# A five-step inversion by columns, single load waits, new engine orders and products with an unread result

## The diff under test

The kernel takes the same inputs and gives the same outputs. The inversion is cut into five pieces (inva to inve) that the plan of VectorE places one by one. It works on the transposed triangle and adds block columns, from the last to the first, in a second buffer that holds rows. The chunks of one window (0 and 4) keep one half instead of two equal ones. The four loads that shared one semaphore have one each, and the low-rank part of the base product comes last. The orders of all four engines are new. TensorE gets 13 products of 128x128 ahead of its first piece and 28 more, in eight places of its plan, whose results nobody reads. ScalarE gets one activation of 128x1 at its start. The buffer mixed moves into the region of the map's weights. The orders of ScalarE and GpSimd and part of those of TensorE and VectorE are left out here.

```diff
+        early = sb("early", [P, 1])
...
-        MARGIN, SKEW = HALF - BLK, BLK * HALF + BLK
+        SKEW = BLK * HALF + BLK
         NB = HALF // BLK
-        solve = sb("solve", [P, MARGIN + 2 * NB * SKEW])
+        PITCH = NB * SKEW
+        solve, solved_rows = sb("solve", [P, 2 * PITCH]), sb("solved_rows", [P, 2 * PITCH])
         prod = sb("prod", [P, 2, BLK * (HALF - BLK) * (HALF - BLK)])
...
+        EARLY = 13
...
+            lora 0, y 0, k 0, v 0, q 0, lora 1, fillgram 8, y 1, gates 0, k_tok 0, q 1, k 1, v_tok 0, map 0,
+            map 1, gram 0, map 2, map 3, gates 1, v 1, lora 2, gram 1, y 2, solved 0, fillstate 1, k 2,
+            add_state 0, answer_own 0, v_tok 1, old 1, v 2, answer_state 1, q 2, solved 1, k_tok 1, k_tok 2,
+            lora 3, lora 4, fillgram 3, add_state 1, answer_own 1, fillgram 3, y 3, old 2, fillgram 3, solved 2,
+            fillgram 4, k 3, add_state 2, q 3, answer_state 2, old 3, answer_state 3, v 3, solved 3, gates 2,
+            answer_own 2, v_tok 2, add_state 3, oT 0, gram 2, old 4, y 4, answer_own 3, v 4, solved 4,
...
+            gates 4, z 1, add_state 7, fc0 1, gram 4, old 8, fc1 1, drive0 1, solved 8, oT 2, answer_state 6,
+            answer_own 6, x2 2, answer_state 7, answer_own 7, add_state 8, drive 1, old 9, z_tok 2, k_tok 5,
...
+            solved 9, z 2, fillchain 2, add_state 9, fc1 2, answer_state 8, old 10, oT 3, fc0 2, solved 10,
...
+            conv_k 0, pick 0, conv_q 0, conv_v 0, pair_k 0, turn 0, norm 0, lanes 0, conv_q 1, conv_k 1,
+            v_tok 0, weigh 0, grid 0, inva 0, pair_k 1, invb 0, turn 1, invc 0, invd 0, inve 0, weigh 1, grid 1,
+            conv_v 1, lanes 1, keep 0, inva 1, invb 1, v_tok 1, right 1, invc 1, invd 1, inve 1, keep 1,
+            conv_q 2, sums 0, right 2, conv_v 2, conv_k 2, keep 2, normal 0, pair_k 2, right 3, conv_k 3,
+            turn 2, conv_q 3, keep 3, conv_v 3, weigh 2, v_tok 2, lanes 2, right 4, sums 1, pair_k 3, conv_v 4,
+            keep 4, grid 2, inva 2, turn 3, right 5, invb 2, normal 1, invc 2, keep 5, invd 2, right 6, inve 2,
+            grid 3, conv_q 4, sums 2, conv_k 4, weigh 3, keep 6, pair_k 4, right 7, v_tok 3, lanes 3, inva 3,
...
-            sp.dma_start(AsT[:, :, :], w_as).then_inc(first_loaded, 16)
+            sp.dma_start(AsT[:, :, :], w_as).then_inc(rank_loaded, 16)
             load_x(0)
-            sp.dma_start(col[:, :], columns).then_inc(first_loaded, 16)
-            sp.dma_start(WbaseT[:, :, :], w_base).then_inc(first_loaded, 16)
-            sp.dma_start(BsT[:, :], w_bs).then_inc(first_loaded, 16)
+            sp.dma_start(col[:, :], columns).then_inc(columns_loaded, 16)
+            sp.dma_start(WbaseT[:, :, :], w_base).then_inc(base_loaded, 16)
...
-            pool.memset(solve[:, :], 0.0).then_inc(blank_ready, 1)
-            pool.wait_ge(first_loaded, 64)
+            pool.memset(solve[:, :], 0.0)
+            pool.memset(solved_rows[:, :], 0.0).then_inc(blank_ready, 1)
+            pool.wait_ge(columns_loaded, 16)
             pool.tensor_scalar(cond2[:, :], cond_rows, ALPHA / RANK, None, ALU.mult).then_inc(cond_ready, 1)
...
+                if not both:
+                    if c == 0:
+                        dve.wait_ge(const_loaded, 16)
+                    after(scaled[c])
+                    part = tick(dve.tensor_scalar(lane_scale[:, 0, :], lane_scale[:, 0, :], const["parity"][:, 0:1], None, ALU.mult))
+                    after(part)
+                    scaled[c] = tick(dve.scalar_tensor_tensor(
+                        out=lane_scale[:, 0, :], in0=lane_scale[:, 1, :], scalar=const["parity"][:, 1:2], in1=lane_scale[:, 0, :],
+                        op0=ALU.mult, op1=ALU.add))
...
+            def scale_triangle(c):
+
+                n = halves_of(c)
                 dve.wait_ge(grid_read, c + 1)
                 after(scaled[c])
                 if c == 0:
                     dve.wait_ge(blank_ready, 1)
-                pitch = NB * SKEW
-                whole = solve[:, MARGIN:MARGIN + 2 * pitch].rearrange("p (h y) -> p h y", h=2)
-                flat = whole[:, :, 0:HALF * HALF]
-                cells = flat.rearrange("p h (r s) -> p s h r", s=HALF)
-                grid_used[c] = tick(dve.tensor_tensor(
-                    cells, grid[:, :, :].rearrange("p s (h r) -> p s h r", h=2),
-                    lane_scale[:, :, :].rearrange("p h (u r) -> p u h r", u=1).broadcast_to([P, HALF, 2, HALF]), ALU.mult))
+                turned = cells(solve, c).rearrange("p h (s r) -> p s h r", r=HALF)
+                scale = lane_scale[:, 0:n, :].rearrange("p h (u r) -> p u h r", u=1).broadcast_to([P, HALF, n, HALF])
+                if n == 2:
+                    source = grid[:, :, :].rearrange("p s (h r) -> p s h r", h=2)
+                else:
+                    own = prod[:, 0, 0:HALF * HALF].rearrange("p (s r) -> p s r", r=HALF)
+                    after(tick(dve.tensor_scalar(own, grid[:, :, 0:HALF], const["parity"][:, 0:1], None, ALU.mult)))
+                    after(tick(dve.scalar_tensor_tensor(out=own, in0=grid[:, :, HALF:WIN], scalar=const["parity"][:, 1:2], in1=own,
+                                                        op0=ALU.mult, op1=ALU.add)))
+                    source = own.rearrange("p s (h r) -> p s h r", h=1)
+                grid_used[c] = tick(dve.tensor_tensor(turned, source, scale, ALU.mult))
                 after(grid_used[c])
-                after(tick(dve.tensor_tensor(
-                    flat, flat, const["strict"].rearrange("p (u y) -> p u y", u=1).broadcast_to([P, 2, HALF * HALF]),
-                    ALU.mult)))
-                nb = 2 * NB
-                own = solve[:, MARGIN:MARGIN + nb * SKEW].rearrange("p (k y) -> p k y", k=nb)[:, :, 0:BLK * HALF].rearrange(
-                    "p k (j s) -> p k j s", s=HALF)[:, :, :, 0:BLK]
-                rows = solve[:, 0:nb * SKEW].rearrange("p (k y) -> p k y", k=nb)[:, :, 0:BLK * HALF].rearrange(
-                    "p k (j s) -> p k j s", s=HALF)
-                for i in range(BLK - 1):
-                    shape = [P, nb, BLK - 1 - i, HALF]
-                    tmp = prod[:, 0, 0:nb * (BLK - 1 - i) * HALF].rearrange("p (k j s) -> p k j s", k=nb, s=HALF)
+                flat = cells(solve, c)
+                made[c] = tick(dve.tensor_tensor(
+                    flat, flat, const["strict"].rearrange("p (u y) -> p u y", u=1).broadcast_to([P, n, HALF * HALF]), ALU.mult))
+
+            def invert_diagonal(c):
+
+                nb = halves_of(c) * NB
+                rows = diagonal_blocks(solve, c)
+                own = rows[:, :, :, 0:BLK]
+                after(made[c])
+                for i in range(BLK - 1, 0, -1):
+                    shape = [P, nb, i, HALF]
+                    tmp = prod[:, 0, 0:nb * i * HALF].rearrange("p (k j s) -> p k j s", k=nb, s=HALF)
                     after(tick(dve.tensor_tensor(tmp, rows[:, :, i:i + 1, :].broadcast_to(shape),
-                                                 own[:, :, i + 1:BLK, i:i + 1].broadcast_to(shape), ALU.mult)))
-                    after(tick(dve.tensor_tensor(rows[:, :, i + 1:BLK, :], rows[:, :, i + 1:BLK, :], tmp, ALU.add)))
-                diagonal = solve[:, MARGIN:MARGIN + 2 * pitch].rearrange("p (r y) -> p r y", y=HALF + 1)[:, :, 0:1]
-                done = [tick(dve.memset(diagonal, 1.0))] * 2
-                for k in range(1, NB):
-                    n = BLK * k
-                    shape = [P, BLK, n, n]
-                    made = [0, 0]
-                    cell = [whole[:, h, 0:HALF * HALF].rearrange("p (r s) -> p r s", s=HALF) for h in range(2)]
-                    part = [prod[:, h, 0:BLK * n * n].rearrange("p (r q s) -> p r q s", r=BLK, q=n) for h in range(2)]
-                    for h in range(2):
-                        after(done[h])
-                        made[h] = tick(dve.tensor_tensor(
-                            part[h], cell[h][:, n:n + BLK, 0:n].rearrange("p r (u s) -> p r u s", u=1).broadcast_to(shape),
-                            cell[h][:, 0:n, 0:n].rearrange("p (u s) q -> p u q s", u=1).broadcast_to(shape), ALU.mult))
-                    for h in range(2):
-                        after(made[h])
-                        done[h] = tick(dve.tensor_reduce(cell[h][:, n:n + BLK, 0:n], part[h], AX_X, ALU.add))
-                after(max(done))
+                                                 own[:, :, 0:i, i:i + 1].broadcast_to(shape), ALU.mult)))
+                    made[c] = tick(dve.tensor_tensor(rows[:, :, 0:i, :], rows[:, :, 0:i, :], tmp, ALU.add))
+                    after(made[c])
+                after(tick(dve.tensor_copy(diagonal_blocks(solved_rows, c)[:, :, :, 0:BLK], own.rearrange("p k i j -> p k j i"))))
+                diagonal = solved_rows[:, 0:nb * SKEW].rearrange("p (r y) -> p r y", y=HALF + 1)[:, :, 0:1]
+                made[c] = tick(dve.memset(diagonal, 1.0))
+
+            def invert_column(c, k):
+
+                n = BLK * k
```

(117 more changed lines are left out.)

57 lines of the change are left out of this document (37 added, 20 removed).

## What the kernel has to compute

```python
# x: (32, 256, 256), cond_8: (32, 8), all float32
def cond(x, w):                       # a linear layer with 8 weighted rank-16 parts
    out = einsum('btc,oc->bto', x, W_base) + b_base
    h = einsum('btc,erc->bter', x, As)
    return out + 2.0 * einsum('bter,eor,be->bto', h, Bs, w)

def attn(x):                          # 16 heads of 16
    q, k, v = (silu(short_conv(x @ W.T, taps, 4)) for W, taps in ...)
    beta = sigmoid(x @ Wb.T)
    q, k = l2norm(q), l2norm(k)       # by head
    for t in range(256):              # delta rule
        v_new = (v_t - k_t @ S) * b_t
        S = S + outer(k_t, v_new)
        o_t = (q_t * 16 ** -0.5) @ S
    o = o * rsqrt(mean(o * o) + 1e-6) * o_norm_w
    return o @ Wo.T

def cond2(x, y):                      # a map of its own for each sequence
    w = einsum('bg,got->bot', y, weight * mask)
    return einsum('bnt,bot->bno', x, w) + bias

def ffn(x):
    y = square(relu(x @ W_fc.T)) @ W_proj.T
    # five steps: mem = 0.9 * mem + y - reset; spikes where mem > 1; mean of spikes
    return spikes / 5

x = x + attn(cond(x, cond_8))
x = x + ffn(cond2(x, cond_8))
```

## The kernel as it stood

| what | value |
|---|---|
| time, median of 2 runs | 256.41 us (256.01 to 256.8) |
| the profiled execution's own time | 256.95 us |
| span of its slowest core, core 2 | 255.2 us |
| spans of the other cores | 249.7 to 254.8 us |
| mean granted clock of TensorE, core 2 | 0.929 |
| TensorE matmul busy | 214.6 us, 4480 instructions |
| VectorE busy | 161.3 us, 368 instructions |
| ScalarE, GpSimd busy | 120.2 us, 95.7 us |

### Profiler output for the unedited kernel

One profiled execution on the slowest core, in us unless ns is written; L12 is line 12 of the kernel. 1 busy time (PEld: TensorE's weight loads), 2 busy tenths in 40 slices (PEclk: granted clock), 3 DMA queues, 4 the chain that ended last, 5 costly groups with the idle time before them and its releaser, 6 DMA issues.

```text
span 255.2 us, 10338 instructions; the slowest of 8 cores (249.7 to 255.2 us)
## 1 busy us (share of the span) xinstructions
PE 214.6 (84%) x4480; PEld 191.4 (75%) x4480; DVE 161.3 (63%) x368; ACT 120.2 (47%) x277; POOL 95.7 (38%) x230
## 2 busy tenths in 40 slices
PE   0586996579994989797789999989988979899991
PEld 0485995459893679697688879978978878779891
DVE  0027989995999857799938998849972222130333
ACT  0349658417554467385435635514432724255240
POOL 1007077357734226486049780440041414140100
PEclk9999997958997599999959999997997999999998
DMA  5999400000000000000000000000000000000000
GB/s 105 274 321 325 153 5 0 3 0 6 3 0 0 3 6 3 5 4 3 3 3 23 6 3 4 3 26 3 0 24 23 5 4 3 5 23 0 23 21 21
DMA packets 3932, 9.20 MB, mean 36 GB/s; under 512 B 560, under 2 KB 2224, under 8 KB 3504
## 3 DMA queue, kind: packets, MB, share of 16 engines
q1 hardware_dynamic: 3888, 8.55, 11.1%
HBM read 7.50 MB, written 1.05 MB: 33 GB/s over the span
## 4 chain that ended last, share of the span: by engine, by line
PE 55%; DVE 29%; issue 8%; ACT 3%; DMA 2%; POOL 1%; SPq 1%; DVEq 0%; ACTq 0%
PE banks L1137 9%; PE banks L1127 8%; PE banks L1017 8%; PE banks L927 7%; DVE prod L582 7%; PE banks L1046 5%; DVE solve L587 4%; PE banks L1085 3%; PE banks L1002 3%; DVE acc L455 3%; PE banks L1109 3%; PE banks L981 3%; DVE solve L571 2%; DVE prod L569 2%; PE banks L967 2%
## 5 line engine op out<-in xcount | busy, mean ns | idle before, releaser
L455 DVE SCALAR_TENSOR_TENSOR acc<-pre,col,acc 128x256 f32<-128x256 f32 (+1 forms) x90 | 33.3, 437 | 17.7 <-ACT acc L719 17.3
L927 PE MATMUL banks<-yT,WqkvT 128*128 128x256 f32 (+1 forms) x120 | 31.4, 422 | 8.8 <-DVE gate_tok L467 4.9
L302 POOL TENSOR_SCALAR by_pair<-kq,cst 128x512 f32<-128x512 f32 (+1 forms) x20 | 28.2, 1424 | 21.7 <-ACT kq L744 21.6
L927 PEld LDWEIGHTS banks<-yT,WqkvT 128*128 128x128 f32 x120 | 24.1, 240 | 12.6 <-DVE gate_tok L467 5.3
L1127 PE MATMUL banks<-region,WfcT 128*128 128x128 f32 x256 | 32.3, 283 | 0.0
L1127 PEld LDWEIGHTS banks<-region,WfcT 128*128 128x128 f32 x256 | 30.6, 197 | 0.8 <-issue 0.6
L614 DVE TENSOR_TENSOR state<-banks,cst 128x512 f32<-128x512 f32 x15 | 10.4, 690 | 24.4 <-PE banks L1046 24.0
L582 DVE TENSOR_TENSOR prod<-solve 128x64 f32<-128x64 f32 (+2 forms) x30 | 21.3, 751 | 0.2
L1046 PE MATMUL banks<-update,k_tok 128*128 128x128 f32 x120 | 17.4, 291 | 1.3 <-issue 1.3
L1137 PE MATMUL banks<-region,WprojT 128*128 128x128 f32 x128 | 17.8, 298 | 0.0
L1046 PEld LDWEIGHTS banks<-update,k_tok 128*128 128x128 f32 x120 | 15.8, 204 | 2.6 <-issue 1.8
(11 more groups left out here) (112 smaller groups left out, 448.8 us busy)
## 6 DMA issues: line engine op xcount, KB each, us to landing
region<-w_map SPq DMA_DIRECT2D x1, 2048.0 KB, 13.0
WfcT<-w_fc SPq DMA_DIRECT2D x1, 1024.0 KB, 16.6
WprojT<-w_proj SPq DMA_DIRECT2D x1, 1024.0 KB, 18.9
out<-region SPq DMA_DIRECT2D x8, 128.0 KB, 1.7
WqkvT<-w_qkv SPq DMA_DIRECT2D x3, 256.0 KB, 6.3
xT<-x SPq DMA_DIRECT2D x3, 256.0 KB, 8.2
cst<-consts SPq DMA_DIRECT2D x1, 330.0 KB, 7.2
xT<-x SPq DMA_DIRECT2D x2, 128.0 KB, 5.8
```

Of the source, the lines that this page charges most:

```text
L302: last = eng.tensor_scalar(by_pair[:, 0:n, :, at:at + HALF], kq[:, 0:n, :, i, :], const["pair"][:, pair:pair + 1], None, ALU.mult)
L455: done[a] = tick(dve.scalar_tensor_tensor(out=part, in0=pre[:, c % 2, s, a * B:(a + 1) * B, k:k + n], scalar=taps[:, s, a, k:k + 1], in1=p ...
L927: last = pe.matmul(dst[:, a * cols:(a + 1) * cols], WqkvT[:, "kqv".index(s), k, a * P:(a + 1) * P], yT[:, c % 2, k, 0:cols], start=(k == 0 ...
```

## Timing with the edit

Faster: a run takes 6.3% less time than it did.

| kernel | measured |
|---|---|
| before, median of 10 runs | 257.8 us (255.5 to 261.6) |
| changed, undisturbed runs | 239.7 to 241.7 us |
| ratio of the two | 0.9365, 95% interval 0.9272 to 0.9458 |
| on the 256.41 us of before | 240.1 us (237.7 to 242.5) |

The median over all runs of the changed kernel, 253.1 us, holds many in which some cores had a lower clock than the rest, and is not used. The profiled run took 241.23 us; its slowest core, core 7, spans 239.4 us.

The account below looks back on a forecast made before the run. VectorE's second inverse was taken to bound the start, a busy TensorE the rest: 67 + 149 work + 3 fillers + 12 waits + 5 lost clock + 5 end on VectorE = 241 us. Predicted 242 us, range 235 to 251.

Parts of the forecast that it names:

- forward by about 4 us: Start of the kernel: single load waits and an early activation bring the first projections about 4 us earlier.
- 0.8 us a chunk: VectorE's inversion: stride-one reads shorten products and triangle scaling, against one more copy, saving 0.8 us in each chunk.
- about 3 us less: Inversions of the one-window chunks: one half instead of two copies saves about 3 us in each.
- the second inverse should be out near 67 us: VectorE's second chunk: front, inversion and orders together bring its inverse from 78.8 to near 67 us, 12 us earlier.
- a sum built from there: Whole kernel: 67 us to the second inverse, then 149 + 3 + 12 + 5 + 5, making 241 us.
- The new orders: Before the second inverse: gram 1 and its inversion no longer stand behind a product and conv_q 2, worth 3 us.
- 3 us outside waits: TensorE's 28 unread products: they add 5 to 7 us, mostly in waits, with 3 us outside waits in the sum.
- Clock lost: TensorE behind the second inverse: 5 us still lost to the lower clock.
- the end on VectorE: End of the kernel: 5 us on VectorE, the last term of the sum.
- TensorE's waits: TensorE behind the second inverse: 12 us of waits in the sum.
- its work: TensorE behind the second inverse: 149 us at full clock, including work moved there, plus 3 us of fillers outside waits.
- The forecast's strongest rival: Fillers and later gram 0 hold TensorE's queue, low clock stays, front's gain turns idle: 257 us; no separate chance given.

## Afterwards

### Why the time was forecast rightly, and where the reasons were not

**The measured outcome and its cause.** The kernel went from 256.4 to 240.1 us, and the prediction said 242 within 235 to 251. The main cause is the shorter inversion on VectorE, and the shorter front comes close behind it. With the new front alone (single load waits, the low-rank part last, work ahead) the kernel took 251.8 us, a ratio of 0.9829. With the new inversion alone it took 250.5 us (0.9753), with both, in the old orders, 242.5 us (0.9490), and with everything the ratio was 0.9365. So the inversion is worth 2.5% alone and 3.4% on top of the front (6.3 and 8.7 us), the front 1.7% alone and 2.6% on top of the inversion (4.4 and 6.7 us), and all the rest 1.3% or 3.2 us. The intervals are about 1% to either side and do not rank the first two. The inversion's share is about half the columns and half the second, equal copy that is no longer made in the first and the last chunk: with the copy made again the kernel took 247.9 us.

**The front, "forward by about 4 us": right at the projections and at the end, not in between.** The first chunk's projections started 5.0 us earlier (9.2 for 14.2 us), and 4.4 us reached the end when the front was changed alone. But on the median of the eight cores the second inverse came only 1.4 us earlier (76.0 for 77.4), and with the new inversion in both it came no earlier at all (71.6 with the new front, 71.4 without it), while the kernel was 6.7 us shorter with it. In the old orders TensorE, once early, stopped in the middle of the second chunk's projections (see the last section). So the front's gain did not go through the second inverse as the prediction has it. How it reached the end is not shown. Without the new front the stretch behind the fifth inverse was 74.5 us long on the median core, and 69.2 us with it.

**The inversion, "0.8 us a chunk" and "about 3 us less" for the one-window chunks: the mechanism right, the sizes nearly.** From its first instruction to its last transpose the third inversion took 12.4 instead of 13.3 us, the fourth 11.6 instead of 12.4, the second 11.8 instead of 13.6, the first 11.9 instead of 15.3, the fifth 9.0 instead of 12.4 (all on the new front in the old orders). That is 10.3 us for five (0.5 us of folding the scales ahead of each one-window inversion not counted), where the prediction's sizes make 3 x 0.8 + 2 x 3 = 8.4 us. The first would have been some 2 us shorter still, by estimate, but for one product that took 2.51 us where its like took 0.44 (see the last section). The product of 128x576 went from 1144 to 767 ns on the mean, that of 128x256 from 620 to 440 ns. What changed in them is the step of one input, from 16 elements to 1, and that the two inputs now lie in two buffers; the two changes were not tried apart. The Trainium skill's page "SBUF — State Buffer" (section "Door 1: The DMA port swizzle") says that accesses within a 16-byte line run at full rate and that each step to a new line costs. The trace agrees in the direction: a step of 16 float32 is 64 bytes, and without it the larger product took a third less.

**The step that failed: "the second inverse should be out near 67 us", and a sum built from there.** The milestone was well placed (68.8 us on the slowest core, 66.4 us on the median one), but the end does not hang on it alone. The kernels with the new inversion in the old orders, with and without the new front, had it at 71.6 and 71.4 us on the median core and ended at ratios of 0.9490 and 0.9753. The new orders brought it 7.2 us earlier (64.4 for 71.6 us, without the 28 products), but the third inverse only 0.5 us (113.6 for 114.1), and the profiled execution's end on the median core 0.5 us. With gram 0 ahead of the map products it moved by 3.4 us on the slowest core and by 1.3 us on the median one, too little for the interval of the times to tell anything.

The sum took TensorE as the limit from 79 us on, since it was busy 156.8 of 175 us, and so gave nothing to the third, fourth and fifth inversions. They counted. With only the first and the last inversion made shorter (one copy for two), the median core was 3.4 us ahead at the second inverse, 4.0 at the third and fourth, 7.1 at the fifth and 6.5 at the end, and the ratio fell from 0.9645 to 0.9490. With the whole new inversion on the new front in the old orders it was 4.4, 5.9, 8.3 and 11.6 us ahead from the second inverse to the fifth, and 12.0 at the end, where the five inversions of one core had become 10.3 us shorter together. So there the time that each inversion saved was carried on, the late ones' too. In the old kernel without the new front it was carried to the fifth inverse, 11.9 us earlier on the median core, but only 7.7 us of it to the end. Behind the fifth inverse stand 69.4 to 72.5 us on the slowest core of seven of the kernels, and 79.6 us on that of the inversion without the new front, which had a clock of 0.81 from 160 to 200 us. In the changed kernel, with its new orders, TensorE was busy 49.6 of the 51.4 us between the third and the fifth inverse at full clock, so there it had hardly any idle time left. What the late inversions are worth in these orders was not measured.

**Why a busy TensorE still had time to give.** Part of its busy time was work at the lower clock. On all eight cores, TensorE's busy time from 120 to 160 us was 35.1 to 36.1 of 40 us before, at a granted clock of 0.87 to 0.96, and 38.8 to 39.5 us after, at 1.00. Two of the cores, before and after (sums of matmul, weight load, VectorE, ScalarE, GpSimd, then the clock):

```profile
120.00:160.00 40.00, 36.13 (x952) 32.97 (x942) 32.87 (x74) 18.86 (x47) 19.35 (x51) 0.91 0.02 7
```

```profile
120.00:160.00 40.00, 39.38 (x955) 35.87 (x954) 29.39 (x75) 21.37 (x49) 21.84 (x69) 1.00 0.03 10
```

With the front alone these figures were 35.8 to 37.5 us at 0.87 to 0.96, and with the new inversion added 36.7 to 39.6 us at 0.96 to 1.00. So the shorter inversion took away idle time of TensorE and time at the lower clock together.

One wait does not decide the clock by itself. Ahead of the third unit TensorE stands still for the state, whose eviction VectorE does only after the second inversion. With the front alone all eight cores waited 2.1 to 2.6 us there. The eight products behind the wait took 3.75 us on the slowest core and 1.97 us on another. TensorE's timeline on core 3, then on core 6:

```profile
75.11 0.43 PE L1011 MATMUL banks<-state,k_parity 128*32 128x64 f32 x16 [2.27 <-DVE state L616]
76.51 3.75 PE L936 MATMUL banks<-yT,WqkvT 128*128 128x256 f32 x8 [0.97 <-ACT yT L703]
```

```profile
77.20 0.43 PE L1011 MATMUL banks<-state,k_parity 128*32 128x64 f32 x16 [2.12 <-DVE state L616]
78.60 1.97 PE L936 MATMUL banks<-yT,WqkvT 128*128 128x256 f32 x8 [0.97 <-ACT yT L703]
```

With the new inversion added, six of the eight cores still waited 2.1 us there, and their products took 3.3 to 3.7 us. The ratio of 3.75 to 1.97 us is near that of the two clock levels, 1.2 and 2.4 GHz. The Trainium skill's page "TensorE: Matmul & The Clock Gate" (section "What's actually happening") names these two levels and ties the lower one to idle time. The trace agrees on the levels, and shows nearly the same idle time ahead of either. How much of the inversion's gain is clock and how much is the plain length of the inversions was not told apart.

**The new orders: over-rated.** The prediction gave them 3 us at the second inverse. They bring it out 7.2 us earlier than the old ones do on the median core (8.7 us on the slowest, without the 28 products), and 1.3 to 1.5 points or 3.5 us at the end. The three kernels with them agree (0.9339 to 0.9365), but each interval overlaps that of the old orders (0.9490, 0.9398 to 0.9582), so their share is likely and not shown.

**The 28 products, "3 us outside waits": wrong by 3 us.** Without them the ratio was 0.9339 against 0.9365 with them. They neither cost nor gain what can be measured with intervals of 1%. They were busy 8.2 us in the trace, and without them TensorE's idle time was 11.0 us longer (28.3 for 17.3), so they lay in its waits. The clock was not better for them: the cores' means were 0.946 to 0.983 with them and 0.961 to 0.978 without. The 13 ahead of the first piece were not tried apart.

**The other terms, on the slowest core behind 68.8 us.** Clock lost was 4 us for 5 forecast, the end on VectorE 5 us for 5. TensorE's waits were 7.7 us besides that for 12, and its work 154 us at full clock, the products included, for 152. So the sum came to 241 for 239.4 us, since the second inverse and the work were each 2 us too small in it, the waits 4 us and the lost clock 1 us too large. That the total fits so well is in part luck. The forecast's strongest rival, that fillers and a later gram 0 eat the gain (257 us), did not come about. Gram 0 did start later (30.7 for 24.7 us) and the clock was 0.50 from 30 to 40 us on the slowest core, but the second inverse was still 10 us earlier.

### What to carry to other kernels

A busy share of 90% does not show that an engine alone is the limit: look where the milestones of the other engine (here each inverse) lie, and price every occurrence of the shortened work, not only the first. Here shortening the first and the last inversion brought the median core 4.0 us ahead up to the fourth inverse and 7.1 us at the fifth. Compare milestones on all cores: between the slowest cores of two kernels the second inverse moved by 0.8 us, between the medians by 4.4 us. An early milestone alone is not a gain: one that came 7.2 us earlier at the second inverse was 0.5 us ahead at the third. Work put into waits to hold a clock should be run once without it.

### What was not expected of the hardware

An early TensorE can stop again further on. In the old orders with the new front, it stood still in the middle of the second chunk's projections, behind six of their sixteen products, where the kernel has no wait. With the front alone this took 0.9 to 3.7 us on the eight cores, with the new inversion added 0.7 to 4.8 us. The slowest core there:

```profile
20.55 1.56 PE L1029 MATMUL banks<-yT,WqkvT 128*128 128x256 f32 x6
26.92 4.11 PE L1029 MATMUL banks<-yT,WqkvT 128*128 128x256 f32 x10 [4.81 <-issue]
```

The kernel before, the one with the new inversion alone and those with the new orders have no such stop at these products on any core. The loads still ran up to about 26 us (DMA share 0.99 from 15 to 25 us). What TensorE stood still for is in no trace.

A full TensorE can stay at the lower clock. In the profiled run of the changed kernel two of the eight cores did the map products at half clock, the others at full. Stretch from 25 to 42 us, core 0 and core 7:

```profile
25.00:42.00 17.00, 16.48 (x280) 15.04 (x280) 15.96 (x39) 11.68 (x22) 9.12 (x11) 1.00 0.22 79
...
25.00:42.00 17.00, 17.00 (x188) 16.29 (x191) 11.58 (x27) 8.61 (x11) 6.84 (x4) 0.53 0.21 75
```

Core 7 came to it from a wait of 1.1 us for a load, was busy all 17 us and was granted 0.53. Core 1, the other one, had waited as long, and the remaining six at most 0.8 us. Core 7 ended at 239.4 us, core 0 at 234.7. Without the 28 products all eight cores had 1.00 in this stretch.

A GpSimd operation can hold up one of VectorE. With the old orders and the new inversion, one product of 128x256 took 2.51 us, where the mean from 60 us on was 0.44. GpSimd masked the map at that time:

```profile
42.78 2.51 DVE L627 TENSOR_TENSOR prod<-solve,solved_rows 128x256 f32<-128x256 f32 x1
```

```profile
42.65 2.36 POOL L399 TENSOR_TENSOR mapT<-mapT,maskT 128x1024 f32<-128x1024 f32 x1 [1.72 <-ACT mapT L891]
```

The product ended 0.3 us after GpSimd's operation did. On each of the eight cores one product met that operation and took 2.33 to 2.54 us. The Trainium skill's page "SBUF — State Buffer" (section "Who interferes with whom") says that a VectorE instruction with two inputs in SBUF contends with a GpSimd instruction that reads SBUF, at a pair of ports that the two engines share. The trace agrees with that.
